# Tile 0's rows turned by TensorE, and the quadratic parts spread over two tiles in a bank of their own

## The chip, the cores and the metric

The kernel runs on one core of one Trainium2 chip. Its engines are TensorE (PE, with PEld for its weight loads), VectorE (DVE), ScalarE (ACT), GpSimd (POOL) and SyncE (SP), which only issues DMAs. The metric is the device time of one execution in microseconds. The kernel before has a median of 1144.54 us over 3 runs (1141.43 to 1146.87).

## The reference

The input x has 2 batches of 2048 tokens of 512 numbers, 4096 tokens in all. A feed-forward pass, an attention that is linear in its mixing, and the same feed-forward pass again, each with a layer norm ahead and a residual:

```python
x = x + 0.5 * ffn(layernorm(x), w_fc, w_proj)
x = x + attn(layernorm(x), W, b)
x = x + 0.5 * ffn(layernorm(x), w_fc, w_proj)

def attn(x, W, b):                       # W is 512 x 1536
    q, k, v = split(x @ W + b, 3)
    qn = q / norm(q, axis=tokens)        # one norm per column and batch
    kn = k / norm(k, axis=tokens)
    return qn * sum(kn * v, axis=tokens)

def ffn(x, w_fc, w_proj):                # 512 -> 2048 -> 512
    h = gelu(bitlinear(x, w_fc))
    return bitlinear(h, w_proj)

def bitlinear(x, w):                     # both layer norm and ternary weights
    gamma = mean(abs(w))
    w_hat = sign(round(w / (gamma + eps))) * gamma
    return absmax_quant(layer_norm(x)) @ w_hat.T
```

The attention needs, for each of the 512 columns, the sums over a batch's tokens of k*k, q*q and k*v. With the Gram matrix G of the batch (512 x 512, the sum over tokens of the outer product of a row with itself) they are quadratic forms: column by column w_k' G w_k, w_q' G w_q and w_k' G w_v, plus terms with the mean row and the bias.

## The kernel before

**Tiles.** A tile is 512 tokens in 4 sub-tiles of 128. There are 8 tiles and two feed-forward passes over them, so the program runs tiles n = 0 to 15; tiles 8 to 15 are the second pass. A tile has 16 steps, one for each sub-tile and quarter of the 2048 hidden columns. A step on TensorE is a first product, `fc` (8 matmuls of 512 columns, into one of the two banks H), and a second product, `proj`, of the step four earlier (8 matmuls of 512 columns, gathered over four steps in bank A of the sub-tile). ScalarE takes the GELU out of H, the high half and the square; VectorE the low half (`hidden`); SyncE issues DMA transposes of both halves, of which the second product reads. Tile 0 has another order: all sub-tiles for one quarter first, since the ternary weights come quarter by quarter. Rows of a tile are normed by `ln_row` (scale and high half on ScalarE) and `ln_low` (VectorE), and turned by DMA transposes (`turn_x`) a tile ahead; the first `turn_x(0, i)` stand behind the start's loads.

**Start.** SyncE loads 4 pieces of x and 4 chunks of the first weights; GpSimd's queue loads 4 chunks of the second weights once chunk 2 of the first is there. The absolute sums of the chunks are shared by VectorE and ScalarE; a small product (line 535) totals them; VectorE then makes the ternary pieces (`ternary`, lines 965 and 967), between its steps of tile 0 (`first`).

**Between.** Tiles 1 to 8 carry Gram products (`gram`, in steps 13 to 15, banks S), added by VectorE (`gram_add`) into `Gacc`; tiles 7 to 14 carry the query products (`q_product`, banks S).

**Quadratic blocks.** Behind tile 4 (batch 0) and tile 8 (batch 1) the second products of the tile are drained and `quad` runs by itself on all engines: 12 transposes complete the symmetric G in two float16 halves (`GH`), 8 groups of 12 matmuls of 512 columns give G times the weights (stationary: blocks of G; moving: the transposed weights U; into banks S and H), VectorE multiplies each with rows of W from HBM, ScalarE and GpSimd do the mean row's part, and 24 float32 products of one column (line 515) sum the 512 rows. Then `quad_scale` makes the row's factors in a chain of small VectorE operations. Tile 5 and tile 9 start fresh: their first four steps have no second product.

**Order.** Every engine has its own program, written out by hand in this order; engines meet by semaphores. A wait of an engine holds all that stands behind it.

The wait that ties first products to activations, and that of the first products to the turned rows:

```python
def fc(n, s):
    i, j = sub_quarter(n, s)
    wait(pe, gelu_done, STEPS * n + s - 1)
    pe.wait_ge(xT_landed[i], 16 * (n + 1))
```

## Time and profile before

| what | before |
| --- | --- |
| median of 3 runs | 1144.54 us |
| the profiled execution | 1145.53 us |
| its span, first to last instruction | 1143.7 us |
| TensorE busy | 1103.9 us, 97% |
| ScalarE busy | 717.6 us, 63% |
| VectorE busy | 674.3 us, 59% |
| GpSimd busy | 93.9 us, 8% |
| mean granted TensorE clock | 0.991 of full |

A busy share says how long an engine had work, not whether that work was on the path. The chain of waits is followed back from the last instruction to what released each one. A timeline row has the start and length in us; behind a bracket stands the idle time ahead of it and what ended that. A matmul's length there is its whole way through the engine: in a row of many, the next row's start tells the pace.

### The profile page before, as it was taken

The page shows a single profiled execution, that of the slowest core. Times are in us where ns is not written, and L with a number is a line of the kernel's source. Part 1 is how long each engine was busy: PE and PEld are TensorE (multiplying, and loading weights), DVE is VectorE, ACT ScalarE, POOL GpSimd, SP SyncE. Part 2 cuts the span into 40 slices and gives each one's busy share as a digit, 9 for nine tenths or more (in the row PEclk, how much of TensorE's full clock was granted, in tenths as well). Part 3 has the DMA queues.
Part 4 walks back from the last instruction along what each step waited for, and adds up shares of the span by engine and source line. Part 5 has one row for each costly group of instructions (what it writes and reads, how often), then busy time and mean ns, then how long its engine had stood idle before and what let it go on. Part 6 is the DMA issues. An engine that isn't in the chain of part 4 may idle for free.

```text
span 1143.7 us, 16661 instructions
## 1 busy us (share of the span) xinstructions
PE 1103.9 (97%) x5548; PEld 524.1 (46%) x5548; DVE 674.3 (59%) x1496; ACT 717.6 (63%) x1596; POOL 93.9 (8%) x111
## 2 busy tenths in 40 slices
PE   0799999999999999999999999999999999999998
PEld 0344454545445545454454554444444444444443
DVE  6875667465557664647656675555645565544534
ACT  4655768677673476776765626584847657474764
POOL 2000200000004110000000040000000000000000
PEclk9999999999999899999999999999999999999999
DMA  9655664545454346464444724564657547573644
GB/s 329 130 104 112 157 127 85 117 87 99 94 111 130 66 89 123 74 111 93 83 85 82 148 84 90 94 135 93 129 97 132 106 95 138 94 136 66 121 96 98
DMA packets 383942, 126.96 MB, mean 111 GB/s; under 512 B 374384, under 2 KB 374384, under 8 KB 383344
## 3 DMA queue, kind: packets, MB, share of 16 engines
q1 hardware_dynamic: 378624, 112.25, 49.9%
q0 software_dynamic: 3680, 13.63, 3.9%
q8 instruction: 45, 0.74, 0.3%
q14 instruction: 41, 0.34, 0.1%
q10 hardware_dynamic: 1552, 0.01, 0.1%
HBM read 25.17 MB, written 8.39 MB: 29 GB/s over the span
## 4 chain that ended last, share of the span: by engine, by line
PE 91%; issue 3%; DMA 2%; POOL 1%; ACT 1%; DVE 1%; SPq 0%; ACTq 0%; POOLq 0%; DVEq 0%
PE H L393 39%; PE A L409 38%; PE S L448 7%; PE S L425 5%; POOL scratch L361 1%; PE H L515 1%; DMA X<-wfT 1%; PE S L432 1%; DMA scratch<-W 1%; ACT scratch L608 0%; DVE wf L967 0%; PE S L566 0%; PE S L549 0%; DMA xT<-scratch 0%; DVE SB L965 0%
## 5 line engine op out<-in xcount | busy, mean ns | idle before, releaser
L393 PE MATMUL H<-wf,xT 128*128 128x512 fp8e4 x2048 | 489.5, 383 | 15.4 <-DVE wf L967 9.7
L409 PE MATMUL A<-wp,scratch 128*128 128x512 fp8e4 x2048 | 482.2, 379 | 0.0
L815 DVE SCALAR_TENSOR_TENSOR scratch<-scratch,kap 128x512 f16<-128x512 f32 x256 | 191.8, 751 | 337.7 <-ACT scratch L630 336.5
L622 ACT ACTIVATE scratch<-H,hscale 128x512 f32<-128x512 f32 x256 | 175.0, 683 | 323.7 <-PE H L393 320.3
L393 PEld LDWEIGHTS H<-wf,xT 128*128 128x128 f16 x2048 | 201.0, 99 | 259.2 <-issue 12.6
L409 PEld LDWEIGHTS A<-wp,scratch 128*128 128x128 f16 x2048 | 200.5, 98 | 242.0 <-issue 1.6
L630 ACT ACTIVATE scratch<-scratch,kap 128x512 f16<-128x512 f32 x256 | 183.3, 716 | 4.8 <-DMA scratch<-scratch 0.5
L637 ACT ACTIVATE dump<-scratch 128x512 f32<-128x512 f32 x256 | 157.4, 615 | 0.0
L448 PE MATMUL S<-U,qT 128*128 128x512 f16 x384 | 88.1, 379 | 0.0
L808 DVE TENSOR_TENSOR scratch<-scratch 128x512 f16<-128x512 f32 x128 | 87.0, 682 | 1.6 <-ACT scratch L614 1.6
L614 ACT ACTIVATE scratch<-scratch 128x512 f16<-128x512 f32 x128 | 79.1, 618 | 0.3
L608 ACT ACTIVATE scratch<-X,nbF,rf 128x512 f32<-128x512 f32 x64 | 51.5, 805 | 38.9 <-issue 22.3
L316 POOL TENSOR_TENSOR pwP<-veP,half 128x2 f32<-128x2 f32 x32 | 22.4, 699 | 588.5 <-DVE veP L834 588.5
L448 PEld LDWEIGHTS S<-U,qT 128*128 128x128 f16 x384 | 37.6, 98 | 45.3
L425 PE MATMUL S<-scratch 128*128 128x512 f16 (+3 forms) x384 | 56.1, 299 | 0.0
L608 ACT ACTIVATE scratch<-X,nbA,rA 128x512 f32<-128x512 f32 x64 | 51.5, 804 | 4.8 <-DMA qT<-scratch 4.6
L885 DVE TENSOR_TENSOR muT<-S,SB 128x512 f32<-128x512 f32 x32 | 22.1, 691 | 48.8 <-PE S L448 48.8
L622 ACT ACTIVATION_READ_ACCUMULATOR scratch<-H,hscale 128x1 f32 x256 | 49.4, 193 | 0.0
L865 DVE SCALAR_TENSOR_TENSOR X<-A,cP,X 128x512 f32<-128x512 f32 x64 | 47.5, 744 | 2.0 <-PE A L409 2.0
L637 ACT ACTIVATION_READ_ACCUMULATOR dump<-scratch 128x1 f32 x256 | 48.3, 188 | 0.0
L856 DVE SCALAR_TENSOR_TENSOR X<-Tsum,nmc,X 128x512 f32<-128x512 f32 x64 | 45.2, 747 | 0.6
L425 PEld LDWEIGHTS S<-scratch 128*128 128x128 f16 x384 | 34.2, 98 | 21.4
(154 smaller groups left out, 577.2 us busy)
## 6 DMA issues: line engine op xcount, KB each, us to landing
out<-X SPq DMA_DIRECT2D x32, 256.0 KB, 2.5
X<-x POOLq DMA_DIRECT2D x14, 512.0 KB, 4.0
scratch<-W SPq DMA_DIRECT2D x8, 768.0 KB, 4.7
X<-wfT SPq DMA_DIRECT2D x4, 1024.0 KB, 9.5
scratch<-scratch SPq DMA_TRANSPOSE x256, 3.1
X<-wpT POOLq DMA_DIRECT2D x2, 1024.0 KB, 7.4
scratch<-wpT POOLq DMA_DIRECT2D x2, 1024.0 KB, 12.1
X<-WT POOLq DMA_DIRECT2D x4, 512.0 KB, 4.6
```

The source lines that it names most:

```text
L393: last = nc.tensor.matmul(H[s % 2][:], xT[:, n % 2, DC * h + c, i * P:(i + 1) * P], wf[:, c, j * D:(j + 1) * D], start=(c == 0 and h == 0) ...
L409: last = nc.tensor.matmul(A[i][:], GT[:, Q % T_RING, 4 * h + f, :], wp[:, 4 * j + f, :], start=(j == 0 and f == 0 and h == 0), stop=(j == ...
L425: last = nc.tensor.matmul(g[:, 0:w], hlA[:, l, s, m * P:(m + 1) * P], hlA[:, r, s, m * P:D], start=(s == 0 and i == 0), stop=(s == SUB - 1 ...
L448: last = nc.tensor.matmul(S[s % 2][:], qT[:, DC * l + c, s * P:(s + 1) * P], U[:, 0, r, c, :], start=(c == 0 and i == 0), stop=(c == DC - ...
L608: nc.scalar.activation(buf[:, s % 2, :], X[:, SUB * t + s, :], ACT.Identity, bias=nb, scale=r).then_inc(ln_v[kind], 1)
L614: nc.scalar.activation(dst[:, 0, s, :], buf[:, s % 2, :], ACT.Copy).then_inc(ln_hi[kind], 1)
L622: nc.scalar.activation(gf[:, Q % G_RING, :], H[s % 2][:], ACT.Gelu, scale=hscale[:, 0:1], accum_out=g_sum[:, n % 2, i, j:j + 1]).then_inc( ...
L630: nc.scalar.activation(GP[:, Q % P_RING, 0:D], gf[:, Q % G_RING, :], ACT.Copy, scale=kap[:, 0:1]).then_inc(hi_done, 1)
L637: nc.scalar.activation(dump[:], gf[:, Q % G_RING, :], ACT.Square, accum_out=g_sq[:, n % 2, i, j:j + 1]).then_inc(sq_done, 1)
L808: V.tensor_tensor(dst[:, 1, s, :], buf[:, s % 2, :], dst[:, 0, s, :], ALU.subtract).then_inc(ln_lo[kind], 1)
L815: V.scalar_tensor_tensor(g[:, D:2 * D], gf[:, Q % G_RING, :], kap[:, 0:1], g[:, 0:D], ALU.mult, ALU.subtract).then_inc(lo_done, 1)
L865: V.scalar_tensor_tensor(X[:, row, :], A[i][:], cP[:, i:i + 1], X[:, row, :], ALU.mult, ALU.add).then_inc(x_sub, 1)
```

## The change

1. **Tile 0 turned by TensorE.** The four DMA transposes of tile 0 go. TensorE turns each sub-tile with 8 transposes into banks that are still free, and ScalarE copies them to `xT`.
2. **Start's loads and sums.** The second weights are loaded by SyncE right behind the first ones. The row scale goes ahead of the absolute sums on VectorE; chunks 0 and 1 are VectorE's, chunk 2 ScalarE's; three of the four second chunks are summed by ScalarE. The second mean is taken at step 1 of tile 0 instead of step 2, a piece of the first weights at step 3 instead of 1. Second products of tile 0 start at step 6 instead of 8.
3. **The quadratic block becomes a part of two tiles** (5 and 6, 9 and 10): step r = 0 to 31 counts through both. It has one bank, SQ, and second products have three (A0 to A2) in turn. There is no drain and no fresh tile. The stationary operand is now a block of U, the moving one is G. For the queries only the upper triangle is used: diagonal blocks at half weight (`GD`, by GpSimd), and the sum is doubled. VectorE multiplies out of SQ with a weight row from HBM and accumulates to one column (`term`); the mean's parts are products of two columns and one broadcast row. GpSimd's queue loads the weight rows. Products stand at r = 10, 12, ... 24, VectorE's terms a step later; `quad_scale` at r = 26, its end at r = 29.
4. GpSimd and VectorE no longer clear `Gacc` and `mu`; the first Gram of a batch overwrites.

The core of the diff:

```diff
+        GH = [region(a, 2048, F16).rearrange("p (h c d) -> p h c d", h=2, c=DC) for a in (4096, 2048)]
+        QW = [[ub[:, 0, :], ub[:, 1, :]], [Gacc[:, 0, :], Gacc[:, 1, :]]]
+        mu_row = [muT[:, 0:512], Gacc[:, 2, :]]
+        GD = [r.bitcast(F16).rearrange("p (h c d) -> p h c d", h=2, c=DC) for r in (muT[:, 512:1024], Gacc[:, 3, :])]
...
+        SQ = bank("SQ")
...
-            for i in range(SUB):
-                turn_x(0, i)
+            for c in range(4):
+                sp.dma_start(wp_st[c // 2][:, 4 * (c % 2):4 * (c % 2) + 4, :],
+                             wp_v[:, 4 * c:4 * c + 4, :]).then_inc(s_wp[c], 16)
...
+                if r == 0:
+                    pool.wait_ge(g_lo, DC * (o + 1))
+                    for h in range(2):
+                        for c in range(DC):
+                            last = nc.gpsimd.tensor_scalar(GD[o][:, h, c, :], GH[o][:, h, c, c * P:(c + 1) * P],
+                                                           0.5, None, ALU.mult)
+                    last.then_inc(gd_ready, 1)
+                    load_row(o, 0, DC, 0)
+                    load_row(o, 1, 2 * DC, 0)
+                if r == STEPS:
+                    load_row(o, 0, 0, 10)
+                    load_row(o, 1, 1, 12)
+                    load_row(o, 0, 2, 13)
+                    load_row(o, 1, 3, 14)
...
+                if r == 0:
+                    for g in range(1, DC):
+                        load_row(o, 0, DC + g, 3 * g - 1)
+                        load_row(o, 1, 2 * DC + g, 3 * g)
+                if r == STEPS:
+                    rsqrt(ip, prod, red_chain, s_pow, o, RC)
+
+            def load_row(o, slot, block, terms):
+                wait(pool, qd, QN * o + terms)
+                pool.dma_start(QW[o][slot], WT_v[:, block, :]).then_inc(s_qw[slot], 16)
...
-                pe.wait_ge(xT_landed[i], 16 * (n + 1))
+                if n == 0:
+                    pe.wait_ge(x0_saved, i + 1)
+                else:
+                    pe.wait_ge(xT_landed[i], 16 * n)
...
+                if j == 0 and n > 0:
+                    pe.wait_ge(x_sub, u - 2)
                 for f in range(4):
                     for h in range(2):
-                        last = nc.tensor.matmul(A[i][:], GT[:, Q % T_RING, 4 * h + f, :], wp[:, 4 * j + f, :],
+                        last = nc.tensor.matmul(A_of(u)[:], GT[:, Q % T_RING, 4 * h + f, :], wp[:, 4 * j + f, :],
...
-                        for k in range(max(0, 3 * (s - 8) // 2), max(0, 3 * (s - 7) // 2)):
+                        for k in range(max(0, 4 * (s - 6) // 3), max(0, 4 * (s - 5) // 3) if s < 15 else 12):
                             proj(0, k)
                     elif s >= LAG:
                         proj(n, s - LAG)
-                    elif not fresh:
+                    else:
                         proj(n - 1, STEPS - LAG + s)
...
+            def quad(o, r):
+
+                if r in (4, 6):
+                    h = (r - 4) // 2
+                    pe.wait_ge((g_hi, g_lo)[h], DC * (o + 1))
+                    if h == 0:
+                        pe.wait_ge(x_sub, SUB)
+                        wait(pe, qd, QN * o)
+                    else:
+                        pe.wait_ge(gt_saved, 2 * o + 1)
+                    ps = SQ[:].bitcast(F16)
...
+                if r == 7:
+                    pe.wait_ge(gt_saved, 2 * (o + 1))
+                    pe.wait_ge(mu_split, 2 * (o + 1))
+                    for j in range(2):
+                        for b in range(DC):
+                            for c in range(DC):
+                                for h in range(2):
+                                    last = nc.tensor.matmul(SQ[:, 8 * j + 2 * b:8 * j + 2 * b + 2],
+                                                            U[:, j, h, c, b * P:(b + 1) * P], mu16[:, c, :],
+                                                            start=(c == 0 and h == 0), stop=(c == DC - 1 and h == 1))
+                    last.then_inc(mean_ready, 1)
+                if r == 8:
+                    pe.wait_ge(mean_saved, o + 1)
+                    pe.wait_ge(mu_diag, o + 1)
+                    for c in range(DC):
+                        last = nc.tensor.matmul(SQ[:, c * P:(c + 1) * P], ones32[:], diag[:, 1, c, :],
+                                                start=True, stop=True)
+                    last.then_inc(mrow_ready, 1)
+                if r in Q_STEP:
+                    k = Q_STEP.index(r)
+                    b = k % DC
+                    if k == 0:
+                        pe.wait_ge(mrow_saved, o + 1)
+                    else:
+                        pe.wait_ge(qd, QN * o + (3 * k if k <= DC else 2 * DC + k))
+                    if k < DC:
+                        for c in range(DC):
                             for i, (l, h) in enumerate(((0, 0), (0, 1), (1, 0))):
+                                last = nc.tensor.matmul(SQ[:], U[:, 1, h, c, b * P:(b + 1) * P], GH[o][:, l, c, :],
+                                                        start=(c == 0 and i == 0), stop=(c == DC - 1 and i == 2))
+                    else:
+                        if k == DC:
+                            pe.wait_ge(gd_ready, o + 1)
+                        for c in range(DC):
+                            for i, (l, h) in enumerate(((0, 0), (0, 1), (1, 0))):
+                                w = U[:, 0, h, c, b * P:(b + 1) * P]
+                                last = nc.tensor.matmul(SQ[:, c * P:(c + 1) * P], w, GD[o][:, l, c, :],
+                                                        start=(c == 0 and i == 0), stop=i == 2,
+                                                        skip_group_check=True)
+                                if c < DC - 1:
+                                    nc.tensor.matmul(SQ[:, (c + 1) * P:D], w, GH[o][:, l, c, (c + 1) * P:D],
+                                                     start=False, stop=False, skip_group_check=True)
+                    last.then_inc(gu_ready, 1)
...
+            def turn_x0(i):
+                pe.wait_ge(ln_lo["F"], i + 1)
+                ps = X0[i][:].bitcast(F16).rearrange("p (k t) -> p k t", k=2 * DC)
+                for h in range(2):
+                    for c in range(DC):
+                        last = nc.tensor.transpose(ps[:, DC * h + c, :], hl[:, h, i, c * P:(c + 1) * P], id16[:])
+                last.then_inc(x0_turned, 1)
+
             pe.wait_ge(const_ready, 7)
+            for i in range(3):
+                turn_x0(i)
...
-            act.wait_ge(s_wf[1], 16)
-            abs_sum(wf_st[:, 1, :], absum[:, 0, 1:2])
             for i in range(SUB):
                 act.wait_ge(s_x0[i], 16)
                 ln_row("F", 0, 0, i, hl)
                 ln_high("F", 0, i, hl)
+            act.wait_ge(s_wf[2], 16)
+            abs_sum(wf_st[:, 2, :], absum[:, 0, 2:3])
             act.wait_ge(s_wf[3], 16)
             abs_sum(wf_st[:, 3, F // 2:F], absum[:, 0, 4:5], turned[:, 0:F // 2])
-            abs_sum_p(0)
-            abs_sum_p(1)
+            for i in range(SUB):
+                act.wait_ge(x0_turned, i + 1)
+                nc.scalar.activation(xT[:, 0, :, i * P:(i + 1) * P],
+                                     X0[i][:].bitcast(F16).rearrange("p (k t) -> p k t", k=2 * DC), ACT.Copy
+                                     ).then_inc(x0_saved, 1)
...
+                if r == 8:
+                    dve.wait_ge(mean_ready, o + 1)
+                    for j, a in ((0, 5 * DC), (1, 3 * DC)):
+                        last = V.tensor_reduce(red[:, a:a + DC],
+                                               SQ[:, 8 * j:8 * j + 8].rearrange("p (b h) -> p b h", h=2), AX.X, ALU.add)
+                    last.then_inc(mean_saved, 1)
+                if r - 1 in Q_STEP:
+                    k = Q_STEP.index(r - 1)
+                    b = k % DC
+                    if k < DC:
+                        term(o, 3 * k, SQ[:], QW[o][0], b, s_qw[0], k, gu=k + 1)
+                        term(o, 3 * k + 1, SQ[:], QW[o][1], DC + b, s_qw[1], k, gu=k + 1)
+                        term(o, 3 * k + 2, mu_row[o], QW[o][1], 4 * DC + b, s_qw[1], k, mrow=True)
+                    else:
+                        term(o, 2 * DC + k, SQ[:], QW[o][k % 2], 2 * DC + b, s_qw[k % 2], DC + b // 2, gu=k + 1, scale=2.0)
+                if r == 26:
+                    quad_scale(o)
+                if r == 29:
+                    quad_scale_end(o)
+
+            def term(o, t, a, w, col, loaded, load, gu=0, mrow=False, scale=1.0):
+
+                dve.wait_ge(loaded, 16 * (6 * o + load + 1))
+                if mrow:
+                    dve.wait_ge(mrow_saved, o + 1)
+                else:
+                    dve.wait_ge(gu_ready, 2 * DC * o + gu)
+                wait(dve, qd, QN * o + t)
+                V.scalar_tensor_tensor(q_dump, a, scale, w, ALU.mult, ALU.mult, accum_out=red[:, col:col + 1]
+                                       ).then_inc(qd, 1)
...
+            ln_scale("F", 0, 0)
             abs_sum(0, 0, F, 0)
-            ln_scale("F", 0, 0)
-            abs_sum(2, 0, F, 2)
-            for i in range(2):
+            abs_sum(1, 0, F, 1)
+            for i in range(3):
                 ln_low("F", 0, i, hl)
             abs_sum(3, 0, F // 2, 3)
-            for i in range(2, SUB):
-                ln_low("F", 0, i, hl)
+            ln_low("F", 0, 3, hl)
...
-                if b < 2:
-                    abs_sum_p(2 + b)
-                if b in (1, 7):
-                    ternary_f((2 if b == 1 else 3) * D, D)
-                if b == 2:
+                if b == 0:
+                    abs_sum_p(3)
+                if b in (3, 7):
+                    ternary_f((2 if b == 3 else 3) * D, D)
+                if b == 1:
...
-                if b in (2, 5, 9, 11):
-                    ternary_p((2, 5, 9, 11).index(b))
+                if b in (1, 5, 9, 11):
+                    ternary_p((1, 5, 9, 11).index(b))
```

On TensorE at the start (`id` is the identity, `absum` the absolute sums, `xT` the turned rows), before:

```order
L535 MATMUL A<-absum,ones 128x5
L393 MATMUL H<-wf,xT 128x512 x48
L542 MATMUL A<-absum,ones 128x4
L393 MATMUL H<-wf,xT 128x512 x24
L409 MATMUL A<-wp,scratch 128x512 x8
```

and now:

```order
L564 MATMUL S<-id,scratch 128x128 x16
L564 MATMUL A<-id,scratch 128x128 x8
L572 MATMUL A<-absum,ones 128x5
L564 MATMUL SQ<-id,scratch 128x128 x8
L400 MATMUL H<-wf,xT 128x512 x32
L580 MATMUL A<-absum,ones 128x4
L400 MATMUL H<-wf,xT 128x512 x24
L416 MATMUL A<-wp,scratch 128x512 x8
```

The transposes stand around the total of the first sums; the second total has moved up from behind six first products to behind four.

On TensorE from the end of tile 4 (`U` are the turned weights, `GH` lies in xT before and in scratch now), before:

```order
L432 MATMUL S<-ones,scratch 128x1 x32
L409 MATMUL A<-wp,scratch 128x512 x32
L487 MATMUL S<-id,xT 128x128 x12
L503 MATMUL H<-U,xT 128x512 x24
L503 MATMUL S<-U,xT 128x512 x24
L503 MATMUL H<-U,xT 128x512 x24
L503 MATMUL S<-U,xT 128x512 x24
L515 MATMUL H<-ones,scratch 128x1 x24
L393 MATMUL H<-wf,xT 128x512 x40
L409 MATMUL A<-wp,scratch 128x512 x8
```

and now, in tile 5 from its step 6 on:

```order
L499 MATMUL SQ<-id,scratch 128x128 x6
L400 MATMUL H<-wf,xT 128x512 x8
L416 MATMUL A<-wp,scratch 128x512 x8
L510 MATMUL SQ<-mu,U 128x2 x64
L400 MATMUL H<-wf,xT 128x512 x8
L416 MATMUL A<-wp,scratch 128x512 x8
L518 MATMUL SQ<-diag,ones 128x128 x4
L400 MATMUL H<-wf,xT 128x512 x8
L416 MATMUL A<-wp,scratch 128x512 x8
L400 MATMUL H<-wf,xT 128x512 x8
L416 MATMUL A<-wp,scratch 128x512 x8
L531 MATMUL SQ<-scratch,U 128x512 x12
```

Between two parts of the quadratic block there is now at least one whole step of first and second product.

On VectorE ahead of the first ternary piece (`absum` absolute sums, `rf` and `nbF` the row scale, `scratch` low halves), before:

```order
L981 TENSOR_REDUCE absum<-X 128x1
L796 TENSOR_TENSOR zz<-rz,vtot 128x4
L799 SCALAR_TENSOR_TENSOR rf<-pw,zz 128x4
L802 SCALAR_TENSOR_TENSOR nbF<-mF,rf 128x4
L981 TENSOR_REDUCE absum<-X 128x1
L808 TENSOR_TENSOR scratch<-scratch 128x512 x2
L981 TENSOR_REDUCE absum<-X 128x1
L808 TENSOR_TENSOR scratch<-scratch 128x512 x2
```

and now:

```order
L837 TENSOR_TENSOR zz<-rz,vtot 128x4
L840 SCALAR_TENSOR_TENSOR rf<-pw,zz 128x4
L843 SCALAR_TENSOR_TENSOR nbF<-mF,rf 128x4
L1146 TENSOR_REDUCE absum<-X 128x1 x2
L849 TENSOR_TENSOR scratch<-scratch 128x512 x3
L1146 TENSOR_REDUCE absum<-X 128x1
L849 TENSOR_TENSOR scratch<-scratch 128x512
```

The row scale has moved ahead of all absolute sums.

## Rows read from the trace of the kernel before

**Rows 1.** The page of the kernel before, its parts 1 and 4.

```profile
PE 1103.9 (97%) x5548; PEld 524.1 (46%) x5548; DVE 674.3 (59%) x1496; ACT 717.6 (63%) x1596; POOL 93.9 (8%) x111
...
PE 91%; issue 3%; DMA 2%; POOL 1%; ACT 1%; DVE 1%; SPq 0%; ACTq 0%; POOLq 0%; DVEq 0%
```

**Rows 2.** The chain of waits in tiles 1 and 10: start us, length us, what.

```profile
147.77 1.73 PE H L393 x8
...
151.22 1.98 PE S L425 x24
153.20 0.78 PE S L432 x32
...
814.00 1.78 PE S L527 x16
```

**Rows 3.** The timeline of TensorE at both blocks: start, length, engine, line, operation.

```profile
352.04 0.83 PE L487 MATMUL S<-id,xT 128*128 128x128 f16 x12
...
381.91 11.22 PE L393 MATMUL H<-wf,xT 128*128 128x512 fp8e4 x40 [0.34 <-DVE red L1136]
...
392.97 1.89 PE L409 MATMUL A<-wp,scratch 128*128 128x512 fp8e4 x8
...
658.18 0.83 PE L487 MATMUL S<-id,xT 128*128 128x128 f16 x12
...
694.69 1.90 PE L393 MATMUL H<-wf,xT 128*128 128x512 fp8e4 x8 [0.51 <-ACT scratch L622]
```

**Rows 4.** The timeline at the first block and in tile 6, several engines.

```profile
352.91 0.69 DVE L1101 COPY xT<-S 128x384 f16<-128x384 f16 x3 [0.43 <-PE S L487]
...
384.87 1.02 POOL L316 TENSOR_TENSOR ip<-prod,half 128x4 f32<-128x4 f32 x1 [11.25 <-DVE prod L1172]
...
466.87 0.17 DVE L780 TENSOR_SCALAR veA<-vtot 128x4 f32<-128x4 f32 x1
...
467.63 1.89 PE L393 MATMUL H<-wf,xT 128*128 128x512 fp8e4 x8
```

**Rows 5.** The page, its parts 5 and 6: groups of instructions, DMA issues.

```profile
L865 DVE SCALAR_TENSOR_TENSOR X<-A,cP,X 128x512 f32<-128x512 f32 x64 | 47.5, 744 | 2.0 <-PE A L409 2.0
...
X<-x POOLq DMA_DIRECT2D x14, 512.0 KB, 4.0
...
scratch<-wpT POOLq DMA_DIRECT2D x2, 1024.0 KB, 12.1
```

**Rows 6.** The timeline of the start, several engines.

```profile
7.93 1.03 POOL L316 TENSOR_TENSOR pw<-ve,half 128x4 f32<-128x4 f32 x1 [3.96 <-DVE ve L782]
...
13.55 0.80 ACT L608 ACTIVATE scratch<-X,nbF,rf 128x512 f32<-128x512 f32 x1
...
17.04 14.38 SPq L239 DMA_TRANSPOSE xT<-scratch  x4
...
19.02 1.04 ACT L672 ACTIVATE qT<-X 128x1024 f16<-128x1024 f32 x1
...
21.34 0.49 DVE L965 TENSOR_SCALAR SB<-X,theta 128x512 f16<-128x512 f32 x1
...
25.78 0.75 DVE L967 SCALAR_TENSOR_TENSOR wf<-X,theta,SB 128x512 fp8e4<-128x512 f32 x1
...
30.50 12.86 PE L393 MATMUL H<-wf,xT 128*128 128x512 fp8e4 x48 [9.65 <-DVE wf L967]
...
34.20 0.69 ACT L622 ACTIVATE scratch<-H,hscale 128x512 f32<-128x512 f32 x1 [8.02 <-PE H L393]
...
40.58 0.67 ACT L622 ACTIVATE scratch<-H,hscale 128x512 f32<-128x512 f32 x1
...
45.80 0.15 DVE L1031 TENSOR_REDUCE gam<-A 128x1 f32<-128x4 f32 x1
...
56.73 1.89 PE L393 MATMUL H<-wf,xT 128*128 128x512 fp8e4 x8
```

**Rows 7.** The line that copies turned weight blocks out of PSUM on ScalarE.

```profile
L705 ACT ACTIVATE U<-S x4: 1000/1004/1007, 179.4 to 256.1; 128x1024 f16<-128x1024 f16 x4
```

More of the change, by code:

```diff
@@ L507, in quad @@
-                for r in (3, 4, 5, 0, 1, 2):
-                    if r == 3:
-                        pe.wait_ge(gu_saved, 2 * (DC * o + 2) + 2)
-                        pe.wait_ge(mw_ready, 3 * (DC - 1) * (o + 1))
-                    if r == 0:
-                        pe.wait_ge(qd, QN * (o + 1))
-                    a = sums[:, r, :] if r < 4 else more[:, r - 4, :]
-                    for c in range(DC):
-                        last = nc.tensor.matmul(H[0][:, DC * r + c:DC * r + c + 1], a[:, c * P:(c + 1) * P],
-                                                ones32[:, 0:1], start=True, stop=True)
@@ L568, in scaled @@
                         last.then_inc(u_ready, 1)
-            tile(0, False, False, first, fresh=True)
+            tile(0, False, False, first)
             tile(1, True, False)
```

384 lines of the change are left out of this document (159 added, 225 removed).

## The prediction

> **What bounds the kernel now.** I read the busy shares first, then the chain of waits. The reader is to see TensorE busy 97% of the span and holding 91% of the chain that ended last [rows 1]. So a step counts only if TensorE does less in it, runs at its lower clock level, or stands still. The price list of TensorE comes from the chain in the middle of the kernel: a group of 8 products of 512 columns takes 1.73 us (0.216 us each, 0.42 ns a column); 12 of 256 and 12 of 128 columns together take 1.98 us; 32 one-column products take 0.78 us; 16 records of float32 products take 1.78 us [rows 2]. A step of a tile is one first and one second group, 3.45 us.
>
> Then I looked in the timeline for where TensorE does not keep this pace. That is in three places: the start up to about 57 us, and the two quadratic blocks behind tiles 4 and 8. Elsewhere the groups follow each other without a gap worth a microsecond.
>
> **The quadratic blocks: what goes.** The first block starts with 12 transposes at 352.04; the second products come back at 392.97, with 40 first products from 381.91 in between [rows 3]. Those 40 are 5 x 1.73 = 8.6 us of work that stays. The block costs 392.97 - 352.04 - 8.6 = 32.3 us. Of that, 2.4 us is clock: the 40 products ask 11.22 us, so part of them runs at the lower level (1.2 GHz), right behind the one-column reduction. The second block runs from 658.18 to 694.69 around 24 first products (5.2 us): 31.3 us [rows 3]. Together 63.6 us.
>
> **What comes instead**, per block, by the price list: 12 transposes 0.7 us (0.83 less the tail of the last) [rows 3]; 64 products of two columns, 64 x 0.78/32 = 1.6 us; 4 float32 products, 8 records, 0.9 us; the key and value half, 48 of 512 columns, 10.4 us; the query half, now only the upper triangle, 4 x (12 x 128 + 3 x (384 + 256 + 128)) = 15,360 columns x 0.42 ns = 6.5 us [rows 2]. Sum 20.1 us, 40.2 for both. It all stays on the path, spread over tiles 5, 6 and 9, 10. Gain 63.6 - 40.2 = 23.4 us. The one-column reduction goes altogether: VectorE takes it in 16 products that accumulate.
>
> **What the spreading can cost.** TensorE now waits at 13 steps of each pair of tiles for another engine, and behind such a wait stands the next first product. I set each against the lead of that engine.
> - Step 7 (mean products) waits for three VectorE copies, a like trio of which took 0.69 us. In tile 6 of before VectorE ends step 6 at 467.04, and TensorE starts the first group of the next step, where the mean products will stand, at 467.63 [rows 4]. So in tile 5 TensorE is late by a few tenths; in tile 9 step 6 has no statistics, and there is slack.
> - Each product from step 10 on needs the bank emptied by VectorE's terms of the last one. Two steps lie between products, at least 6.9 us; three terms at 0.74 us (the nearest row reads PSUM and is as wide) [rows 5] end some 2.3 us into the first, or 3.9 where VectorE is behind. Slack 3 to 4.6 us, so nothing is paid.
> - The weight rows come by GpSimd's queue. A 512 KB load of that queue lands after 4.0 us, one amid the start's traffic after 12.1 us [rows 5]. In tile 5 GpSimd stands behind the statistics of step 11, so the second pair of rows lands about 3 us into step 13 and VectorE waits for it; TensorE wants the terms only in step 14, after 11.5 us. Nothing is paid at 4.0 us.
> - The scale chain moves into step 10 of tiles 6 and 10. Its first 15 small operations take 3.0 us (from the restart at 381.91 to GpSimd's power at 384.87) [rows 3, 4], with four more 3.9 us. They stand ahead of that step's low half, whose second products come four steps later, and of the row scale of step 12, for which ScalarE waits with activation 13 behind it. Counted from the start of step 10 in tile 6, estimated from the steps before it: chain and two full VectorE steps 14 us, ScalarE's row and copies 4 us, so activation 13 ends at 18.3; TensorE asks for it in step 15, at 5 x 3.45 + 4.5 of Gram products = 21.8. In tile 10, without Gram products, it is 17.0 against 17.3.
> Bounds for all of this: nothing, and one step (3.45 us) per block. I take 0.75 us a block, near the nothing that the leads show: 1.5 us. Three second-product banks instead of four cost nothing: each is asked for again four steps (13.8 us) after its result was taken.
>
> **The start.** The first product waits until 30.50. VectorE began its first ternary piece at 21.34, and the first group needs only the first four, over at 26.5 (the piece that the row names is one of a later quarter that ended at the same moment). So the wait that ended last is the DMA transposes of tile 0: issued from 17.04, 14.38 us for the four [rows 6], beside the second weights' load. The change takes them out and moves three things:
> - The row scale no longer stands behind an absolute sum: GpSimd's power ends at 8.96, the scale at about 9.4. ScalarE's four rows start there instead of at 13.55 and take 19.02 - 13.55 = 5.5 us: 14.9. Then one weight chunk (twice the 1.04 us of half a chunk) and the half: 18.3 instead of 20.1. VectorE's sums end about then too.
> - From ScalarE's sum to the first ternary piece it takes 21.34 - 20.1 = 1.2 us. So the pieces run from 19.5, and the fourth ends at 24.7 instead of 26.5. The first product starts near 20.8, paced by the pieces; its group ends at 25.6.
> - ScalarE copies four turned blocks out of PSUM, 1.0 us each as a like copy of tile 2 [rows 7], then takes two sums: 22.3, 26.5. The first activation comes at 26.5 instead of 34.20 [rows 6].
>
> VectorE then reaches the second mean at 33.9 instead of 45.80. One ternary piece of four chunks (3.6 us) and one low half now come behind it, so its real lead is 7.5 us. TensorE's groups 2 to 6 are paced by activations, 2.1 us apart ((40.58 - 34.20)/3); from 37.8 on it has no wait left, with 6 groups done. Time lost until then: 37.8 - 6 x 1.73 = 27.4 us. Before, the last gap ends ahead of the first group at 56.73 with 10 groups done [rows 6]: 39.4 us. Gain 12.0 us. In this reckoning VectorE stays 3 to 5 us ahead of what TensorE asks through tile 0, so its smaller lead does not bind. If the groups from 31 to 37 run at the lower level, as the first of before did (48 products in 12.86 us instead of 10.4) [rows 6], 2 us go. I take 11. Bounds: 12, and 4 if the second weights land late.
>
> **The sum.** 23.4 - 1.5 + 11 = 32.9 us off the profiled execution's 1145.53 (span 1143.7): 1112.6. That execution lies 1.0 us above the median of 1144.54, so for a median I say 1112.
>
> The Trainium skill (TensorE: Matmul & The Clock Gate, Back-to-back issue gap) puts a sustained 128-column product with its weight load at about 81 ns. The row speaks otherwise: of 1.98 us the 12 of 256 columns take 1.3, which leaves some 56 ns for each of the 128-column ones [rows 2]. By the page the 60 such products a block would cost 25 ns more each, an estimated 3 us for both blocks, and the sum would be 1115; by the row it stays.
>
> **The rivals.**
> 1. The start gives only 4 us: tile 0 stays bound by VectorE's pieces, or the second weights land late behind the first in one queue. For it: the pieces stand one behind the other on VectorE, and its lead is smaller than TensorE's. Against it: what TensorE asks lies 3 to 5 us behind. 1112 + 7 = 1119.
> 2. Short products do not keep the pace, each with its own weight load. If none took under 0.1 us, that would be 60 x 0.046 + 64 x 0.076 = 7.6 us a block, 1127. Against it: rows 2, where products of 128 columns and of one column each keep theirs. The page's pace is the mild form.
> 3. Partial stalls: 26 waits at 0.5 us, 13 us: 1125.
> 4. The other side: one bank for all products ties TensorE to rows that GpSimd loads. If a row lands not after 4.0 but after 12.1 us [rows 5], VectorE's terms come some 8 us later, past 3 to 4.6 us of slack, and 14 products wait about a step each: 48 us, 1160. It decides from 39 us of stall, 2.8 us a product. Against it: in tiles 5 to 10 only transposes, stores and single loads run beside the rows.
> 5. The change doesn't do it: other waits take back nearly all the gain.
>
> **How the numbers follow.** Forecast (1105 to 1117) 0.66; small start 0.12; short products 0.06; partial stalls 0.09; slower 0.04; nothing 0.03. A measurement can tell about 0.5% (5.7 us) from no change. Faster 0.93, same 0.03, slower 0.04. At the low end the range takes no stall and the full start (1109.5) and 5 us for what the lists may overstate; at the high end rivals 1 and 3 up to 1124, with about 1 in 10 beyond.
>
> **What would show it.** Right: first products from about 21 us and no TensorE gap after 40; groups of 12 products into the quadratic bank in tiles 5, 6, 9 and 10 at 2.6 us, query groups at 1.6; no lower clock near 350 and 640; span near 1111. Wrong: TensorE idle ended by VectorE's accumulating products or their rows (rivals 3, 4), query groups over 2 us (rival 2), a gap of TensorE between 40 and 60 us ended by a ternary piece or an activation (rival 1).

## The result, and the profile after

The changed kernel takes 1109.77 us, the median of four runs (1109.53 to 1110.0); the kernel before, on the same chip, 1144.99 us (1141.43 to 1146.87). The ratio is 0.9696, with a 95% interval from 0.9672 to 0.972. The profiled execution took 1110.0 us, its span 1108.2: 35.5 us less than the span of before, where 32.9 were forecast.

First the page of the kernel after: busy time of each engine, TensorE's granted clock in 40 slices, and the chain of waits by engine.

```profile
PE 1085.2 (98%) x5700; PEld 518.4 (47%) x5700; DVE 658.4 (59%) x1527; ACT 709.3 (64%) x1580; POOL 86.7 (8%) x127
...
PEclk9999999999999999999999999999999999999999
...
PE 95%; ACT 2%; DMA 1%; issue 1%; DVE 0%; SPq 0%; POOL 0%; ACTq 0%; DVEq 0%
```

TensorE now holds 95% of the chain instead of 91% [rows 1], and no slice shows a lower clock; the trace has its first record of the clock only at 28.3 us, so the clock of the start is not told by this page. What it still waits for is in the list of its waits: engine, tile, line, whom it waited for, us in total, times, longest.

```profile
PE S L564 <- DVE scratch L849: 15.8, 1, 15.8
PE H L400 <- DVE wf L1132: 1.6, 4, 0.9
PE H L400 <- ACT scratch L659: 0.8, 2, 0.5
PE A L572 <- DVE absum L1146: 0.6, 1, 0.6
PE S L554 <- DVE Gacc L921: 0.5, 1, 0.5
PE H L400 <- issue: 0.2, 1, 0.2
```

All lie in the first 38 us but for two. The fifth is a row of float32 products that before had as well. Of the third, one wait of 0.36 us stands at 491.44, in tile 7: ScalarE waits there for the DMA transposes of the query rows, and before has a like wait of 0.18 us at 515.76. No line of the quadratic parts is in the list. The timeline of the start, several engines, to be held against [rows 6]:

```profile
10.30 0.81 ACT L645 ACTIVATE scratch<-X,nbF,rf 128x512 f32<-128x512 f32 x1 [8.07 <-DVE nbF L843]
...
15.78 1.89 ACT L730 ACTIVATE qT<-X 128x2048 f16<-128x2048 f32 x1
...
15.80 1.87 PE L564 MATMUL S<-id,scratch 128*128 128x128 f16 x16 [15.80 <-DVE scratch L849]
...
17.83 1.22 DVE L1146 TENSOR_REDUCE absum<-X 128x1 f32<-128x1024 f32 x1 [0.97 <-DMA X<-wfT]
...
20.20 0.49 DVE L1130 TENSOR_SCALAR SB<-X,theta 128x512 f16<-128x512 f32 x1
...
21.62 1.01 PE L400 MATMUL H<-wf,xT 128*128 128x512 fp8e4 x2 [0.88 <-DVE wf L1132]
...
25.45 5.43 PE L400 MATMUL H<-wf,xT 128*128 128x512 fp8e4 x18 [0.28 <-DVE wf L1132]
...
26.59 0.69 ACT L659 ACTIVATE scratch<-H,hscale 128x512 f32<-128x512 f32 x1
...
33.40 0.16 DVE L1195 TENSOR_REDUCE gam<-A 128x1 f32<-128x4 f32 x1 [0.54 <-PE A L580]
...
37.49 1.89 PE L400 MATMUL H<-wf,xT 128*128 128x512 fp8e4 x8 [0.18 <-issue]
```

TensorE's last gap ends at 37.49 with 6 groups done: 37.49 - 6 x 1.73 = 27.1 us lost, against 39.4 before. And tile 5, with the first quadratic part, TensorE and VectorE:

```profile
350.06 0.50 PE L499 MATMUL SQ<-id,scratch 128*128 128x128 f16 x6
350.40 1.89 PE L400 MATMUL H<-wf,xT 128*128 128x512 fp8e4 x8
...
360.07 0.68 DVE L959 COPY scratch<-SQ 128x384 f16<-128x384 f16 x3
...
361.09 1.74 PE L510 MATMUL SQ<-mu,U 128*128 128x2 f16 x64
362.70 1.89 PE L400 MATMUL H<-wf,xT 128*128 128x512 fp8e4 x8
...
383.44 2.75 PE L531 MATMUL SQ<-scratch,U 128*128 128x512 f16 x12
...
389.07 0.68 DVE L991 SCALAR_TENSOR_TENSOR diag<-SQ,scratch 128x512 f32<-128x512 f32 x1
...
397.48 2.75 PE L531 MATMUL SQ<-scratch,U 128*128 128x512 f16 x12
```

The part that a next group adds to the clock is read from start to start: the 6 transposes 0.34 us, the 64 products of two columns 1.61 us. A key product stands 2.60 us, a query group 1.65 us. None of these rows has a bracket, so nothing was waited for.

### The profile page after: what moved, and what is told of

The parts are those of the page before. It is cut to its first block, busy times and chain, and to the rows that moved or that the text cites. A ratio compares the mean times of both kernels' runs of the same rounds, so it can differ in the third digit from the quotient of the medians.

```text
span 1108.2 us, 16984 instructions
## 1 busy us (share of the span) xinstructions
PE 1085.2 (98%) x5700; PEld 518.4 (47%) x5700; DVE 658.4 (59%) x1527; ACT 709.3 (64%) x1580; POOL 86.7 (8%) x127
## 4 chain that ended last, share of the span: by engine, by line
PE 95%; ACT 2%; DMA 1%; issue 1%; DVE 0%; SPq 0%; POOL 0%; ACTq 0%; DVEq 0%
PE A L416 39%; PE H L400 39%; PE S L455 7%; PE S L432 5%; PE SQ L531 2%; ACT qT L730 1%; PE SQ L543 1%; PE SQ L416 1%; PE S L439 1%; PE SQ L539 0%; DMA X<-x 0%; ACT scratch L645 0%; PE S L604 0%; ACT scratch L659 0%; PE S L587 0%
## 5 line engine op out<-in xcount | busy, mean ns | idle before, releaser
L416 PE MATMUL A<-wp,scratch 128*128 128x512 fp8e4 x2016 | 475.6, 379 | 0.0
L400 PEld LDWEIGHTS H<-wf,xT 128*128 128x128 f16 x2048 | 198.7, 98 | 240.7 <-DVE wf L1132 3.5
L416 PEld LDWEIGHTS A<-wp,scratch 128*128 128x128 f16 x2016 | 197.3, 98 | 237.8
```

The lines of the kernel that those rows point to most:

```text
L400: last = nc.tensor.matmul(H[s % 2][:], xT[:, n % 2, DC * h + c, i * P:(i + 1) * P], wf[:, c, j * D:(j + 1) * D], start=(c == 0 and h == 0) ...
L416: last = nc.tensor.matmul(A_of(u)[:], GT[:, Q % T_RING, 4 * h + f, :], wp[:, 4 * j + f, :], start=(j == 0 and f == 0 and h == 0), stop=(j ...
```

## The experiments

Twelve kernels ran. "After" is 1109.77 us throughout; before had a median between 1144.73 and 1144.93 beside them.

### The old start with the new quadratic parts

```
- tile 0 turned by TensorE, second weights on SyncE's queue, new orders
+ DMA transposes, second weights on GpSimd's queue, before's orders
```

> The quadratic parts of after with the start of before: DMA transposes for tile 0, the second weights on GpSimd's queue, the old order of the absolute sums, of the ternary pieces and of tile 0's second products. Theory (the start is worth what its lost time shows, 39.4 - 27.1 = 12.3 us, the quadratic part the rest): 1109.8 + 12.3 = 1122, the first product again near 30.5, TensorE's last gap again near 57 us, and no gap in tiles 5, 6, 9 and 10. Rival (the start's gain is partly given back later, at least a third of it): 1118 or less. Rival (the two parts are not additive, because the fourth second-product bank is shared with the quadratic parts and the old order asks for it later): 1125 or more.

Measured: 1121.71 us (1121.47 to 1122.43). So the quadratic part is worth 1144.93 - 1121.71 = 23.2 us and the start 11.9. Both rivals fall. One thing came otherwise than expected: the last gap ends at 51.80 with 8 groups done, 38.0 us lost and not 39.4. The products behind that gap run at full clock here, while in before the granted clock is 0.50 from 52.4 to 55.7 us.

### Tile 0 turned by the DMA, with the new orders

```
- turn_x0(i) on TensorE, copies out of PSUM on ScalarE
+ for i in range(SUB): turn_x(0, i)   # DMA transposes; second weights on GpSimd's queue
```

> After, with tile 0 turned by the DMA transposes alone and the second weights on GpSimd's queue as in before; all orders of the engines stay new, so the row scale still goes ahead of the absolute sums. Theory (the DMA transposes were the wait that ended last): ScalarE's rows end near 15.5 as in after, the four transposes are issued between 15 and 20 and take about 14 us, first product at 29 to 30.5, 7 to 11 us lost: 1117 to 1121. Rival (the order of the scale and of the sums carries the gain): first product by 23, 1110 to 1113.

Measured: 1118.42 us (1117.9 to 1118.67), inside the range. Of the start's 11.9 us the turning, together with the queue of the second weights, is 8.7 and the orders are 3.3; no run parts the turning from the queue. The DMA transposes, first of the old start, then of this run:

```profile
17.84 13.87 SPq L254 DMA_TRANSPOSE xT<-scratch  x4
```

```profile
15.55 16.49 SPq L254 DMA_TRANSPOSE xT<-scratch  x4
```

and TensorE's first products, again of the old start and then of this run:

```profile
30.71 13.25 PE L400 MATMUL H<-wf,xT 128*128 128x512 fp8e4 x48 [9.05 <-DMA xT<-scratch]
```

```profile
30.09 7.45 PE L400 MATMUL H<-wf,xT 128*128 128x512 fp8e4 x24 [10.05 <-DMA xT<-scratch]
```

Issued 2.3 us earlier, the four transposes took 2.6 us longer beside the weight loads, and the first product came only 0.6 us sooner. So most of the 3.3 us of the orders is not in the first product. It is behind it: the second total, for which the pieces of the second weights wait, comes at 40.28 instead of 43.80, and TensorE's last gap ends at 44.69 with 6 groups done (34.3 us lost) instead of at 51.80 with 8 (38.0 us). Against after, the last gap accounts for 34.3 - 27.1 = 7.2 of the 8.2 us between the two spans. The other 1.0 us is one wait of TensorE in tile 7. ScalarE idles there for the DMA transposes of the query rows, 5.85 us in this run and 4.80 in after. TensorE's row, in this run and then in after:

```profile
499.68 1.90 PE L400 MATMUL H<-wf,xT 128*128 128x512 fp8e4 x8 [1.41 <-ACT scratch L654]
```

```profile
491.44 1.90 PE L400 MATMUL H<-wf,xT 128*128 128x512 fp8e4 x8 [0.36 <-ACT scratch L659]
```

### The old order of row scale and sums

```
- ScalarE: rows, sum of chunk 2, half sum;  VectorE: scale, sums 0 and 1
+ ScalarE: sum of chunk 1, rows, half sum;  VectorE: sum 0, scale, sum 2
```

> After, with only the old order of the row scale and the absolute sums (ScalarE's sum of a whole weight chunk and VectorE's first sum ahead of the rows); tile 0 is still turned by TensorE. Theory (ScalarE's four rows start some 3.5 us later, one whole chunk less behind them, so its chain of sums, copies and second sums ends 1.8 us later, as the prediction has it): the first piece near 21.5 to 22, the first activation near 28.4, 1111.6. Rival (the sums are bound by the last weight chunk, for which VectorE waited 0.97 us until 17.83 in after, and the order is worth nothing): 1109.8 to 1110.4.

Measured: 1111.45 us (1110.95 to 1112.5), 1.7 us more than after; the first activation came at 28.97. The step of the prediction that put 1.8 us on this order holds, although VectorE's last sum waits for the last weight chunk until 17.83 in after.

### The query half as full products

```
- 12 x 128 columns and 9 shorter products of the upper triangle, times 2
+ 12 products of 512 columns
```

> After, with the query half as full products: 12 of 512 columns per group instead of the 21 shorter ones of the upper triangle, and the factor 2 gone. Theory (columns are paid, short products with their own weight load cost nothing extra, and TensorE's time there goes to the end one to one): 8 groups x (2.60 - 1.65) = 7.6 us, 1117.4. Rival (the term's step has room and part of the longer group hides): 1113 or less. Rival (longer groups eat the lead of the row loads, so waits appear behind them): 1120 or more.

Measured: 1117.55 us (1117.34 to 1119.32), 7.8 us more. TensorE's time in these steps reaches the end one to one, and the triangle is paid by its columns.

### Each of VectorE's products three times

```
+ two more scalar_tensor_tensor with accumulation into a spare column ahead of each term
```

> After, with each of VectorE's 32 accumulating products done three times (the first two into a spare column). A term is 0.69 us and stands 0.82 us apart, so three terms end 4.9 us later, one term 1.6 us later. In after's trace the terms of a product end 3.2 (first key product), 5.9, 7.4 (second, third) and 4.2 us (fourth) before TensorE wants the bank, those of the query products 5 us or more. Theory (slack of 3 to 7 us): about 2 us of TensorE wait behind the first and the fourth key product, 2 to 3 us a block, 1112 to 1117. Rival (no slack, every late term is paid): 8 x 4.9 + 8 x 1.6 = 52 us, 1160. Rival (the terms lie off the path altogether, or the waits are taken back in the next steps): 1110.

Measured: 1120.88 us (1120.34 to 1121.49), 11.1 us more, 4 above my range. TensorE's waits in this run:

```profile
PE SQ L534 <- DVE diag L999: 7.1, 3, 4.8
...
PE SQ L542 <- DVE diag L999: 0.7, 1, 0.7
```

That is 7.8 us. Another 2 us are clock: the granted clock falls during the longest wait and is 0.50 from 703.1 to 709.9 us, and the twelve products behind it take 4.80 us instead of 2.75. About 1 us is left that these rows do not show. The longest wait stood where I had expected none, at the third key product of tile 9. Rows of GpSimd, VectorE and TensorE there:

```profile
690.52 0.69 DVE L999 SCALAR_TENSOR_TENSOR diag<-Gacc 128x512 f32<-128x512 f32 x1
...
694.03 1.00 POOL L317 TENSOR_TENSOR pw<-ve,half 128x4 f32<-128x4 f32 x1 [20.36 <-DVE ve L826]
695.00 1.14 POOL L376 DMA_DIRECT2D Gacc<-WT  x2
...
698.92 0.68 DVE L995 SCALAR_TENSOR_TENSOR diag<-SQ,Gacc 128x512 f32<-128x512 f32 x1
...
705.74 4.80 PE L534 MATMUL SQ<-scratch,U 128*128 128x512 f16 x12 [4.80 <-DVE diag L999]
```

The nine terms push back the row statistics behind them on VectorE; GpSimd's power waits for those, and the next pair of weight rows stands behind the power on GpSimd. In after GpSimd issues this pair at 688.43, so the rows now go out 6.6 us later. They are not what TensorE waits for, though: both land 3.1 us after their issue, the later by 698.7, and VectorE comes to the terms at 698.92 without a gap, instead of at 692.35 in after. What it does between the two groups of terms has moved back as a whole, and then nine terms run where three ran. A lead that is read at one product is not the lead of the next, as late terms push back all that stands behind them on their engine.

### Row loads that land late

```
+ for _ in range(5): pool.dma_start(spare[...], WT_v[:, block, :])   # ahead of each row load
```

> After, with five copies of the same row block to a spare tensor in memory issued on GpSimd's queue ahead of each of the 24 row loads (the spare tensor is never read), so that a row lands some 8 to 17 us after its issue instead of 2.9. In after's trace the rows of the second key product are issued at 385.1 and TensorE asks for their terms at 397.5, so they may land 9.9 us late; all later rows may land 13 us or more after issue. Theory (the tie is there, but the lead of the rows is 10 to 15 us and not the 3 to 4.6 us of rival 4): TensorE waits for the terms of the second key product alone or nearly so, up to 5 us a block, 1110 to 1122. Rival 4 of the prediction (each of the 14 products waits about a step): 1140 to 1160. Rival (the copies' traffic holds up the DMA transposes, and TensorE waits for those and not for terms): 1115 or more with the waits on the second products.

Measured: 1227.34 us (1218.38 to 1235.78), 117.6 us more than after and slower than before. My theory falls. TensorE's longest waits in the middle of this run, its issues (KB each, median us from issue to landing) and the timeline of GpSimd and VectorE:

```profile
PE SQ L538 <- DVE diag L998: 43.7, 4, 17.7
PE A L423 <- DMA scratch<-scratch: 30.3, 5, 12.4
PE SQ L546 <- DVE diag L998: 16.9, 2, 10.7
```

```profile
scratch<-WT POOLq DMA_DIRECT2D x12, 256.0 KB, 13.3
Gacc<-WT POOLq DMA_DIRECT2D x12, 256.0 KB, 14.1
```

```profile
391.28 2.51 POOL L378 DMA_DIRECT2D spare<-WT  x5
...
410.78 0.69 DVE L998 SCALAR_TENSOR_TENSOR diag<-SQ,scratch 128x512 f32<-128x512 f32 x1 [10.61 <-DMA scratch<-WT]
411.77 2.41 POOL L378 DMA_DIRECT2D spare<-WT  x5 [14.46 <-DVE diag L998]
```

It is a cycle. Terms wait for rows, the next rows are issued behind the terms that free their place, and a turn takes 20 us where the kernel gives it two steps and a key product, 9.5 us. TensorE waits 43.7 + 16.9 = 60.6 us for terms, at six products. But the run does more than delay rows: TensorE waits another 30.3 us for the DMA transposes of the activations, which land up to 32.4 us after their issue beside the copies, and 6.5 us at most in after. So the last rival holds as well, and the 117.6 us are not the price of late rows alone. Much of the rest is clock, 0.958 in the mean.

### Two copies a row, ahead of the rows and behind them

```
+ for _ in range(2): ...   # ahead of each row load; in the second run as many, behind the pair
```

> After, with two copies to the spare tensor ahead of each row load instead of five. The run with five copies cost 117 us; its trace shows a cycle: a pair of rows issued at 391.28 has landed at 410.78, the terms follow, and only then is the next pair issued, at 411.77; the period is 20 us where two steps and a key product are 9.5 us. Theory (cycle: terms, row load, landing, terms; its length is paid beyond 9.5 us, at each key product behind the first): the second row of a pair lands 9 to 10 us after the first issue, the cycle is 12 us, 1.3 + 2 x 2.5 us a block and some us of lower clock behind the stalls: 1120 to 1128. Rival (a lead that each row has by itself, 10 us for the second key product and 13 to 15 us for the others, so only the second key product stalls): 1112 to 1114.

> The same number of copies on the same queue as in the run with two copies a row, but issued behind each pair of rows (or behind the single row of the query half) and not ahead, so the rows land early and traffic and GpSimd's issue time stay. Theory (the landing of the rows is what costs, not the traffic or GpSimd's time): 1110 to 1112. Rival (traffic beside the DMA transposes costs): about as the run with the copies ahead, with waits of TensorE on second products and transposes.

Measured: 1120.3 us (1117.32 to 1122.02) with the copies ahead, where a row lands after 6.5 to 8.8 us; 1110.04 us with them behind, where it lands after 3.7 to 4.6 us. Of the four runs with them behind three lie between 1109.41 and 1110.15 and one at 1118.23, for which no cause is on record. Traffic and GpSimd's time are the same in both (GpSimd is busy for 25.9 and 26.6 us between 640 and 760), and in both some DMA transposes of the activations land late (15.3 and 13.7 us at most), for which TensorE waits 0.5 and 0 us. So the landing of the rows is what costs here. The total fits the cycle, but that is in part luck, as the place was told wrong: the second to fourth key product of tile 5 stood without a wait and the first query product waited 2.3 us, while in tile 9 the fourth key product waited 3.8. TensorE's waits with the copies ahead:

```profile
PE SQ L538 <- DVE diag L998: 4.1, 2, 3.8
PE SQ L546 <- DVE diag L998: 3.0, 2, 2.3
```

The clock adds some 2.6 us: it is 0.50 from 714.2 to 721.0 us, and the twelve products behind the wait of 3.8 us take 5.30 instead of 2.75.

### All eight products in one go

```
- Q_STEP = [10, 12, 14, 16, 18, 20, 22, 24]
+ all eight in step 10, their terms in step 11, the row loads ahead of them on GpSimd
```

> After, with the eight products of a quadratic part one behind the other in step 10 of tiles 5 and 9, with nothing between them; the arithmetic, the bank, the terms and the row loads are the same. Theory (the leads come from the two steps of other products between them): a key product then takes a row load of 3 us, three terms of 0.82 us and the hand-overs, some 6.3 us instead of 2.6; a query product 3 us instead of 1.65; 14 to 20 us of stall a block, 1138 to 1150, which is about before's time with old start. Rival (the gain comes from less arithmetic, not from the spreading): 1110 to 1115.

Measured: 1150.18 us (1149.19 to 1151.59), 40.4 us more than after and 1.0048 of before (1.003 to 1.0066). The rival (less arithmetic alone) falls. TensorE, the second and third key product and the second query group:

```profile
380.21 4.45 PE L529 MATMUL SQ<-scratch,U 128*128 128x512 f16 x12 [3.53 <-DVE diag L988]
387.18 4.45 PE L529 MATMUL SQ<-scratch,U 128*128 128x512 f16 x12 [2.52 <-DVE diag L988]
...
405.22 0.23 PE L537 MATMUL SQ<-muT,U 128*128 128x128 f16 x1 [0.85 <-DVE diag L988]
```

A key product takes 6.97 us from start to start instead of 2.60. The waits of both blocks are 16.1 + 10.1 = 26.2 us; most of the other 14 us is clock: between 370 and 412 us the granted clock is 0.84, and the key products behind a wait take 4.3 to 4.45 instead of 2.75 us. The row load that I had in the sum is not in it: the pair issued from 379.62 has landed by 383.8, and VectorE starts the terms at 384.75, when the product ends. So in one bank the arithmetic that went would have been given back by waits and clock had it not been spread. A block in one go that uses several banks, as before's did, was not run.

### Work taken off ScalarE at the start

```
- ScalarE: scaled 16-bit copies of the activations (and, in the third run, of tile 0's rows)
+ GpSimd: the first six / the first two / the first two and the four row copies
```

> After, with the first six scaled copies of the activations to 16 bits (0.72 us each on ScalarE) made by GpSimd, which idles there. From its sums on ScalarE works without a pause until 37.5 in after, and TensorE's groups 3 to 6 follow its activations 2.04 us apart. Theory (ScalarE paces the end of the start): a step falls to about 1.35 us on ScalarE, below TensorE's 1.73, TensorE's lost time falls by 1 to 2 us: 1108 to 1109. Rival (GpSimd's copy takes far longer than 1 us, the DMA transposes of the first activations come late, and nothing or less than nothing is gained): 1110 or more. Rival (TensorE's low clock until 28 us and the second total at 33 us bind, not ScalarE): 1109.5 to 1110.

> After, with the scaled 16-bit copies of the first two activations alone on GpSimd, ahead of its wait for the second weights, so that VectorE's sum is not held up as it was in the run with six. Theory (ScalarE paces groups 3 to 5, and the second total binds at 32.2 where VectorE's sum ends): the total goes from 33.09 to about 32.3, 0.3 to 0.8 us less: 1109.0 to 1109.5. Rival (GpSimd's copies of 1.55 us and VectorE beside them hold the low halves up): 1110 or more.

> As the run with two scaled copies on GpSimd, and GpSimd also makes the four 16-bit copies of tile 0's rows (0.63 us each on ScalarE), and ScalarE copies the first turned block ahead of its half sum, while the last weight chunk is still landing. Theory (ScalarE's chain from 10.3 us on sets the start's tail): its second sums end about 0.9 us earlier, 0.7 to 1.5 us less than after: 1108.3 to 1109.1. Rival (GpSimd's copies take longer than ScalarE's rows, VectorE's low halves and the transposes come later, and the first total moves back): 1110 or more.

Measured: 1111.13 us (1110.88 to 1113.09) with six copies, 1110.17 (1109.18 to 1110.78) with two, 1109.76 (1109.48 to 1110.95) with two and the rows: nothing gained, and with six 1.4 us lost. All three theories miss, and the last run lies between its theory and its rival. Rows of the run with two copies, GpSimd, VectorE, TensorE:

```profile
27.16 4.87 POOL L380 TENSOR_SCALAR scratch<-scratch,kap 128x512 f16<-128x512 f32 x2 [17.75 <-ACT scratch L665]
...
30.58 1.12 DVE L867 SCALAR_TENSOR_TENSOR scratch<-scratch,kap 128x512 f16<-128x512 f32 x1 [1.54 <-POOL scratch L380]
...
34.04 0.35 PE L586 MATMUL A<-absum,ones 128*128 128x4 f32 x2 [1.71 <-DVE absum L1195]
```

ScalarE did get ahead (TensorE's fourth group started at 30.42 instead of 31.35), but GpSimd's first copy is over only when VectorE goes on at 30.58, 3.4 us after its start, where ScalarE's takes 0.72. VectorE's low half waits for it, and the sum behind it moves the second total from 33.09 to 34.04. ScalarE and VectorE are both full there (9.4 and 8.9 of the 9.5 us from 28 to 37.5 in after); taking work from one made the other late. I found no version that beats after.

## Why the prediction held, and where it did not

The likeliest case came, 2.2 us below its number. Rivals 1 and 3 fall with it: the start gave 11.9 us and not 4, and no wait of a quadratic part is left. Step by step:

- **The sum of the quadratic parts**: forecast 23.4, measured 23.2 with the old start. Its terms stand in the trace as priced: transposes 2 x 0.34, products of two columns 1.61, float32 0.89, a key product 2.60, a query group 1.65 where 1.6 was taken; together 20.2 us a block.
- **The stall allowance**, 0.75 us a block, was mis-sized: TensorE waited for nothing there. In step 7, where I had it late by a few tenths, VectorE's three copies ended at 360.75 and the mean products began at 361.09. VectorE did not wait for the second pair of rows in tile 5 either: issued at 385.10, they were there when it came to them at 389.07. The slack that I put at 3 to 4.6 us measures 3.2, 6.0, 7.0 and 4.3 us behind the four key products and 5.9 behind the first query group.
- **The start's gain** was mis-sized too: 11 taken, 11.9 measured. By the lost time of the profiled executions it is 12.3 against before and 10.9 against the run with the old start, where no lower clock follows the last gap. I had taken 1 us off for products at the lower clock between 31 and 37 us. There were none: the three groups from 31.35 to 37.49 keep 0.216 us a product, and between them TensorE waits for activations, 2.04 us apart, which the sum already had. These two terms, 1.5 and 0.9, less the 0.2 that the quadratic parts fell short of their 23.4, are the 2.2 us.
- **The times inside the start** came 0.7 to 0.9 us later than told up to the first product (rows at 10.30 for 9.4, first piece 20.20 for 19.5, first product 21.62 for 20.8), as 9.4 was an early start for the rows: in the other runs with this order they start between 9.42 and 10.80. Later they agree: first activation 26.59 (26.5), second mean 33.40 (33.9), last gap 37.49 (37.8). That is in part luck: from the first row to the end of its sums ScalarE took 16.3 us where I had 17.1, and the two errors offset. That the DMA transposes ended last is shown by the run that keeps them, where the first product waits for them until 30.09; that the new orders would do more behind the first product than ahead of it I had not seen.
- **Short products**: those of 128 columns with their own weight load start 55 ns apart in the query groups of after, as the prediction's 56 had it. TensorE's timeline:

```profile
420.51 0.22 PE L539 MATMUL SQ<-muT,U 128*128 128x128 f16 x1
420.57 0.22 PE L543 MATMUL SQ<-scratch,U 128*128 128x128 f16 x1
420.62 0.22 PE L539 MATMUL SQ<-muT,U 128*128 128x128 f16 x1
```

The Trainium skill (TensorE: Matmul & The Clock Gate, Back-to-back issue gap) puts a sustained one at about 81 ns; the trace does not agree, and rival 2 falls in its mild form too.
- **Rival 4** had the right tie, but not the way in which it is paid. I took the slack as a fixed lead and reckoned 48 us, spread over 14 products, for rows that land after 12.1 us. It is a cycle with a length: rows after 3 to 4.6 us cost nothing, and after 6.5 to 8.8 us 10.5 us, clock included. After 13 to 14 us TensorE waits 60.6 us for terms at six products; the 117.6 us of that run also hold the transposes that its copies delay, so a price for late rows alone is not shown there. In after rows land after 2.9 to 3.1 us, so this case did not come.

Open: what the turning is worth without the other queue for the second weights, and what an unspread block in several banks would cost.

## What to carry to other kernels

Price a moved block by what TensorE does in it, and then ask of each new wait for the whole cycle that feeds it (product, terms, the load that the terms release, landing): it is free only while a turn is shorter than the work put between two products. In this kernel spreading the products was worth more than the waits that it removed, since most of the long waits were followed by products at the lower clock. Where two helpers were both full, a gain on one showed up as the other's wait.

## What the chip showed that I had not expected

- A wait of TensorE costs more than its length: 26.2 us of waits cost 40.4 us in the run with eight products in one go, and a wait of 4.8 us was followed by twelve products in 4.80 instead of 2.75 us, at a granted clock of 0.50. It is not so each time: behind the 2.3 us wait in tile 6 of the run with two copies ahead, and behind the wait of 2.9 us that ends at 51.80 in the run with the old start, the granted clock reads 1.00.
- Four DMA transposes issued 2.3 us earlier, with the weight loads in flight in both runs, took 16.49 instead of 13.87 us; why is not shown. Beside five copies a row on GpSimd's queue one took up to 32.4 us to land, where the median of after is 3.1.
- GpSimd turned a 128x512 float32 tile to 16 bits in 0.68 us as a plain cast (2.73 us for four) but in 1.5 us (6.19 us for four) to 3.2 us with a scale per partition, and VectorE's low half beside it took 1.12 instead of 0.75 us. Spans on GpSimd are rough in these profiles.
- In the start the granted clock of after prints as 1.00, and yet TensorE was slow: 18 products took 5.43 us from 25.45 (0.30 us each instead of 0.216), and the first 24 transposes stand 0.107 us apart where those of tile 5 stand 0.056 us apart (six in 0.34 us). The trace of after has no record of the clock before 28.3 us. That of the run with the copies behind the rows begins at 18.0 us and has 0.50 from 21.5 to 28.2 us, the lower of the two levels. There, as in after, the products of a group start 0.43 us apart up to 28 us and 0.216 us apart behind it. So the lower clock held the products and, by their pace, the transposes. In that trace the clock is 1.00 from 18.0 to 21.5 us, TensorE having run nothing but transposes till then, 0.107 us apart; the last eight transposes, in that stretch, stand 0.055 us apart.
- The Trainium skill (TensorE: Matmul & The Clock Gate, Part 4: PE-mode transpose) gives about 275 ns for one 128x128 transpose in a kernel. That is the length of one, not the pace: here six take 0.50 us from the first start to the last end, the last starting 0.28 us in, so that one is 0.22 us long. The trace lies below the page's figure.
